# Layer-norm rows of later chunks: a 32x32 transpose and 128-byte runs instead of a scattered store, and normalization one step later

**Profiler page.** How to read it: one execution, slowest core, us unless ns; L and a number is a source line. 1 busy time by engine, 2 the same in 40 slices (tenths; PEclk the granted TensorE clock), 3 DMA queues, 4 the chain that set the end, 5 groups by cost and what they waited for, 6 DMA issues and landing times.

```text
span 1427.5 us, 18280 instructions; the slowest of 8 cores (1406.2 to 1427.5 us)
## 1 busy us (share of the span) xinstructions
PE 1345.1 (94%) x6208; PEld 608.9 (43%) x6208; DVE 776.4 (54%) x710; ACT 678.5 (48%) x730; POOL 181.0 (13%) x334
## 2 busy tenths in 40 slices
PE   3999999938999999997999999999599999999999
PEld 2444444413444444443444444444244444444444
DVE  3763277706557407874537623777354760476623
ACT  2656676600045557870007556866001654777400
POOL 3111001101111111011101111111011111111110
PEclk9999999968999999998999999999799999999999
DMA  9789859985742422657863242457786323222574
GB/s 222 154 181 187 179 101 220 170 92 133 200 148 74 132 87 93 192 66 120 175 205 94 79 144 78 114 169 48 136 184 199 103 76 102 78 78 58 76 127 132
DMA packets 68154, 185.84 MB, mean 130 GB/s; under 512 B 14432, under 2 KB 14432, under 8 KB 68064
## 3 DMA queue, kind: packets, MB, share of 16 engines
q0 software_dynamic: 35328, 100.68, 37.5%
q1 hardware_dynamic: 32736, 83.98, 18.8%
HBM read 197.19 MB, written 34.63 MB: 162 GB/s over the span
## 4 chain that ended last, share of the span: by engine, by line
PE 84%; DMA 7%; another core or an unknown queue 3%; DVE 3%; issue 2%; ACT 1%; SPq 1%; POOL 0%; DVEq 0%; ACTq 0%; POOLq 0%
PE pb L324 83%; DMA ms_s<-rstd 4%; DMA al<-ms_s 2%; DMA xa<-xt 1%; DVE tmp L469 1%; DVE tmp L465 1%; DVE tmp L462 1%; SPq L820 0%; DVE xt_sb L430 0%; DVE tmp L486 0%; SPq L858 0%; ACT tmp L691 0%; ACT tg L667 0%; PE pb L337 0%
## 5 line engine op out<-in xcount | busy, mean ns | idle before, releaser
L324 PE MATMUL pb<-y,ring 128*128 128x512 bf16 x2304 | 497.9, 379 | 0.0
L324 PEld LDWEIGHTS pb<-y,ring 128*128 128x128 bf16 x2304 | 225.4, 98 | 271.8
L324 PE MATMUL pb<-xn,ring 128*128 128x512 bf16 x1536 | 334.3, 380 | 1.3 <-ACT xn L563 1.3
L324 PE MATMUL pb<-xs,ring 128*128 128x512 bf16 x1024 | 228.9, 382 | 7.5 <-DMA ring<-wr 7.4
L324 PEld LDWEIGHTS pb<-xn,ring 128*128 128x128 bf16 x1536 | 150.5, 98 | 182.7 <-issue 3.1
L451 DVE SCALAR_TENSOR_TENSOR tmp<-u,cv,tmp 128x1024 f32<-128x1024 bf16 x96 | 123.3, 1284 | 117.4 <-ACT tmp L618 112.3
L324 PE MATMUL pb<-gg,ring 128*128 128x512 bf16 x768 | 169.0, 379 | 0.0
L324 PE MATMUL pb<-ka,ring 128*128 128x512 bf16 x512 | 123.2, 396 | 48.6 <-DVE tmp L486 48.6
L613 ACT ACTIVATE u<-pb 128x1024 bf16<-128x1024 f32 x48 | 49.3, 1027 | 251.4 <-PE pb L324 251.4
L324 PEld LDWEIGHTS pb<-xs,ring 128*128 128x128 bf16 x1024 | 100.7, 98 | 130.8 <-issue 12.0
L441 DVE SCALAR_TENSOR_TENSOR xs<-xn,cv,sh 128x1024 bf16<-128x1024 bf16 x32 | 41.1, 1285 | 198.0 <-ACT sh L597 197.6
(11 more groups left out here) (72 smaller groups left out, 985.0 us busy)
## 6 DMA issues: line engine op xcount, KB each, us to landing
xa<-x SPq DMA_DIRECT2D x32, 512.0 KB, 8.5
out<-xa SPq DMA_DIRECT2D x31, 512.0 KB, 5.0
xt_sb<-xt SPq DMA_DIRECT2D x27, 512.0 KB, 6.5
ring<-lwi_s POOLq DMA_DIRECT2D x36, 384.0 KB, 3.4
ring<-lwg_s POOLq DMA_DIRECT2D x36, 384.0 KB, 3.4
xt_sb<-x SPq DMA_DIRECT2D x24, 512.0 KB, 4.7
ring<-wo POOLq DMA_DIRECT2D x32, 384.0 KB, 7.7
ring<-wi_s POOLq DMA_DIRECT2D x36, 256.0 KB, 3.0
```

The costliest lines, as they stand in the source:

```text
L324: mm = e.matmul(psum[n % 4][:, h * HT:(h + 1) * HT], w[:, k * 128:(k + 1) * 128], moving(k, h), start=(k == 0), stop=(k == nk - 1))
```

**Timings so far.**

- time, median of 3 runs: 1423.39 us (1419.88 to 1424.97)
- the profiled execution, its own time: 1429.02 us
- span of its slowest core (7): 1427.5 us
- spans of the eight cores: 1406.2 to 1427.5 us
- busy: PE, DVE, ACT, POOL: 94%, 54%, 48%, 13% of the span
- PE waiting for DVE's L486, cores 0 to 7: 50.1, 46.4, 42.5, 47.2, 36.8, 36.5, 54.1, 48.6 us
- one store of 1/std, issue to landing, median of 3: 33.5 us for 4 KB
- one broadcast of a row, issue to landing, median of 6: 6.8 us for 512 KB
- third chunk, end of ACT's roots for j = 6 and 7: 944.1 us
- third chunk, last statistics on DVE (L405) start, take: 949.81 us, 0.21 us
- third chunk, ACT's Tanh for j = 9, 10 (L662) start: 950.47 us, 965.27 us

**Task.**

```python
# x: (8, 4096, 1024) float32; H = 1536
xn = (x - mean(x, -1)) / sqrt(var(x, -1) + 1e-5)
# first branch: gated linear recurrence
gate = xn @ Wg.T;  u = xn @ Wi.T
y = causal_conv4(u) + conv_b
ig = sigmoid(y @ lru_Wi.T + bi);  rg = sigmoid(y @ lru_Wg.T + bg)
alpha = exp(-8 * softplus(lam) * rg);  beta = sqrt(1 - alpha**2 + 1e-6)
h[t] = alpha[t] * h[t-1] + beta[t] * ig[t] * y[t]
b1 = (gelu(gate) * h) @ Wo.T
# second branch: token shift and squared relu
xr = mu_r * xn + (1 - mu_r) * shift(xn);  xk = mu_k * xn + (1 - mu_k) * shift(xn)
b2 = sigmoid(xr @ W_r.T) * (relu(xk @ W_k.T)**2 @ W_v.T)
out = x + b1 + b2
```

**Change tried.** The store of the two sets of scales changes its form. Before, two DMAs wrote `[128, 8]` tiles to DRAM with the partition as the fastest index, so each element of 4 bytes went by itself. Now DVE copies the means into `ms[:, 0:8]`, writes 1/std into `ms[:, 8:16]`, transposes `ms` in blocks of 32x32 into `ms_t`, and four DMAs write 16 partitions of 32 contiguous floats (128 bytes) each. The scales are computed after j = 8 of the recurrence instead of j = 9, and ACT takes their square root after the roots of j = 6 and 7 instead of those of j = 8 and 9. In the tail, the normalization of feature tile 0 moves from step 1 to step 2 (numbered from 0), and all others one step with it; the loads of feature tiles 3 to 7 follow, from steps 1 to 5 to steps 3 to 7.

```diff
@@ vector_program: stats
-                e.wait_ge(d_ms, 32 * (c - 1))
+                e.wait_ge(v_mc, c - 1)
@@ vector_program: scales
         def scales(c):
+            e.wait_ge(v_mv, NB * (c + 1))
+            e.wait_ge(v_tr, c - 1)
+            e.tensor_copy(ms[:, 0:NB], mv[:, 0::2]).then_inc(v_mc, 1)
             e.wait_ge(a_sd, later_set(c))
-            if c == 1:
-                e.wait_ge(g_xtn, NB)
-            e.reciprocal(rstd[:, :], sd[:, :]).then_inc(v_ln, 1)
+            e.reciprocal(ms[:, NB:2 * NB], sd[:, :]).then_inc(v_ln, 1)
+            e.wait_ge(v_mc, c)
+            e.wait_ge(v_ln, later_set(c))
+            e.wait_ge(d_ms, 64 * (c - 1))
+            e.transpose(ms_t[:, :], ms[:, :]).then_inc(v_tr, 1)
@@ vector_program: main loop
-                elif j == 9:
+                elif j == 8:
                     scales(c + 1)
...
-                if not last and 1 <= s < 9:
-                    normalize(c + 1, s - 1)
+                if not last and 2 <= s < 10:
+                    normalize(c + 1, s - 2)
@@ scalar_program
-                if hi == 10 and not last:
+                if hi == 8 and not last:
                     deviation(c + 1)
@@ sync_program: rows
-            e.wait_ge(v_ln, later_set(c))
-            to = ms_d.ap().rearrange("r (b p) -> r p b", p=BT)
-            e.dma_start(to[2 * c], mv[:, 0::2], allow_slow_non_contiguous=True
-                        ).then_inc(d_ms, 16)
-            e.dma_start(to[2 * c + 1], rstd[:, :], allow_slow_non_contiguous=True
-                        ).then_inc(d_ms, 16)
-            e.wait_ge(d_ms, 32 * c)
+            to = ms_d.ap()[2 * c:2 * c + 2, :].rearrange("r (b g q) -> g (r b) q", b=NB, g=4)
+            e.wait_ge(v_tr, c)
+            for g in range(4):
+                e.dma_start(to[g], ms_t[32 * g:32 * g + 2 * NB, :]).then_inc(d_ms, 16)
+            e.wait_ge(d_ms, 64 * c)
             e.wait_ge(v_scan, 12 * (c - 1) + 11)
@@ sync_program: tail
-                if not last and 1 <= s < 6:
-                    load_features(c + 1, s + 2)
+                if not last and 3 <= s < 8:
+                    load_features(c + 1, s)
```

More of the change, by code:

```diff
@@ L147, in build_program @@
     nmr = sb("nmr", [128, NB], F32)
+    ms = sb("ms", [128, 32], F32)
+    ms_t = sb("ms_t", [128, 32], F32)
     pb = stack.enter_context(nc.psum_tensor("pb", [128, 4 * T], F32))
@@ L176, in build_program @@
     v_ln = sem("v_ln")
+    v_mc = sem("v_mc")
+    v_tr = sem("v_tr")
     v_xc = sem("v_xc")
@@ L512, in vector_program @@
         e.memset(xn_tiles(0, 0, ND, 15, 1), 0.0).then_inc(v_ms, 1)
-        e.wait_ge(v_ms, 5)
+        e.memset(ms[:], 0.0).then_inc(v_ms, 1)
+        e.wait_ge(v_ms, 6)
         due = []
```

**Predicted.** The prediction took TensorE to bound the kernel and summed 1423 - 49 - 3 - 9 + 2 = 1364 us; as cores with a shorter wait gain less, it forecast 1366 us, range 1356 to 1382 us.

**Outcome.** Change in run time: -4.1%.

The changed kernel took 1362.59 us (median; 1421.64 us before): a ratio of 0.9585, 95% interval 0.955 to 0.9619, so about 4.1% faster. Medians are of all executions and ratios of the undisturbed ones alone: one of the changed kernel's four took 1587.79 us, with one die at a granted clock of 0.85 to 0.87. The eight cores, which had spread over 21 us, now end within 2 us of each other (1358.7 to 1360.7 us).

The account below looks back on a forecast made before the run.

Parts of the forecast that it names:

- the store's own latency: Third chunk: scales ready at 974.7 us, but the store takes 33.5 us, so VectorE waits for the rows and frees PSUM late.
- its 7 us for a broadcast: Third chunk: after the 33.5 us store, the broadcast of the scales takes 7.3 us more.
- the whole wait would go: TensorE's three waits for a PSUM tile that VectorE frees, one per chunk preparing a successor: all 48.6 us should go.
- four small stores take about 5 us: Even with 5 us for the new stores, values are in DRAM before the eleventh scan ends, near 980 us.
- time lost at a lower clock: TensorE runs slower while restarting after each wait, clock 0.83 against 1.00: 2.9 us lost each time, some 9 us in three.
- The wait for `wr`: First tail, where the scattered store fills the queues: of TensorE's 7.4 us waiting for `wr`, 3 us counted as gain.
- the change's own cost: Set against the gains: 1 us for copy and transpose, plus ScalarE's later Tanh; entered in the sum as 2 us.
- cores whose wait was shorter gain less: Step from the sum of 1364 us to the forecast of 1366 us, for cores with a shorter TensorE wait.
- ScalarE's earlier square root: It waits for the last statistics until 950 us, delaying the next Tanh by 6 us; PSUM tiles still free in time.
- The strongest case for slower: ScalarE's wait delays the gate stage 6 us per chunk while rows stay late behind DMA traffic: 1435 us; slower 0.02.
- the earlier start: The store of the scales starts one recurrence earlier, about 6.5 us, so the broadcast starts near 980 us, not 1009 us.
- the later normalization: Normalization now stands behind the second gated product, so nothing TensorE needs before 1004 us depends on the rows.

**Why the prediction was right.**

The prediction was 1366 us with a range of 1356 to 1382 us; the kernel took 1362.59 us against 1421.64 us before, a ratio of 0.9585 (0.955 to 0.9619).

**The main cause** is the form of the store. The means and 1/std were written to DRAM as 2048 separate elements of 4 bytes per chunk, and two broadcasts brought them back as rows. In the profile of before, 4 KB of them took up to 51.8 us to land. The rows came back too late, and VectorE stood in the first normalization of the tail. Behind it in VectorE's program comes a gated product, which reads a PSUM tile and so frees it for TensorE; it came too late three times, 36 to 54 us in all by core. With nothing but the new form of the store (transpose on VectorE, runs of 128 bytes, everything else at its old place) the kernel took 1363.0 us, the time of the full change, and that wait was gone on all eight cores. That is shown, not argued.

**That the rows were late through the store's own latency** was only half of it. The prediction read the profiled core, where in the third chunk the store took 33.5 us and the broadcast 7.3 us. On four of the other cores the store landed there in 10 to 12 us, and the broadcasts of 512 KB took 21 to 26 us; VectorE still waited 63 to 83 us for the rows, in three times, on every core. With the new form the broadcasts took 6 to 9 us on all cores. So the form cured two delays, of which the prediction named one, and its 7 us for a broadcast was right for the other cores only because the form had changed. Why the broadcasts were slow where the store was quick is open.

**That TensorE bounds the kernel and that the whole wait would go** was right: the wait of 48.6 us on the profiled core became 0, and the page gives no idle time before the `wv` products. In the third tail the broadcast now leaves 0.08 us after the eleventh scan, as forecast; in the first it leaves 5.4 us after it, because the store is slower there. The Trainium skill ("VectorE: DVE Perf Modes", section "The three transpose paths") states that this transpose works on blocks of 32x32 and not across them, which is the form used here. The transpose of 128x32 elements took 0.21 us and the copy, reciprocal and transpose together 0.9 us up to the next instruction, off the path, since in the tail VectorE waited 1.57 us for TensorE before the second gated product.

**That four small stores take about 5 us** was a safe bound in the second and third chunks (1.8 and 2.7 us) and wrong in the first, where the queues are busy with other traffic: 13.5 us. It cost nothing, as the rows still came in time.

**That TensorE would get back time lost at a lower clock** was right, and came to a little more than the 9 us forecast. The granted clock, 0.978 on average on the profiled core before and 0.83 in the stretch with the 16 us of idling, is 1.000 on every core after, and the busy time of the same 6208 matmuls fell by 11.3 us: 7.5 us in the `wv` products, which restart after the three waits, and 2.7 us in the group that holds the `wr` products, where the wait for weights ended; that restart the forecast left out. Full clock is here the 2.4 GHz level; before, the clock fell after TensorE had stood idle and was full again later in the tail. In the third tail the 16 matmuls behind the 16.3 us of waiting took 6.55 us, the next 16 took 3.62 us. The Trainium skill ("TensorE: Matmul & The Clock Gate", section "Part 1: The HAM clock gate") says that idling halves the clock and activity restores it; the traces agree, with 6.55 us against 3.62 us for the same number of matmuls.

**The wait for `wr`, of which 3 us were counted,** went entirely (7.4 us on the profiled core; 0 to 4.1 us on the others). The store was not only late itself, it held up others: with the old store added to the changed kernel as traffic for which no row waits, the kernel took 1379.55 us, 17 us more, and in the first tail of its slowest core the `wr` tiles of 256 KB took 23.2 us instead of 5.3 us. That traffic ran later in the tail than the old store did, so the 17 us are not a share of the gain. The prediction had this term but took it for small. The Trainium skill ("DMA: Bandwidth & Descriptors", section "Rules for kernel authors") states that a non-contiguous last dimension becomes one descriptor per element; the traces agree: the small packets (under 512 B) fell from 14432 to 8576, by 5856, close to the 3 x 2048 elements that went away (3 x 64 runs of 128 bytes took their place).

**The sum.** On the profiled executions 48.6 + 7.4 + 11.3 = 67.3 us went, against spans of 1427.5 and 1360.7 us, 66.8 us apart; so the 2 us counted for the change's own cost are not there. The prediction's sum was smaller, 49 + 3 + 9 - 2 = 59 us, and it took it from the median (1423 us), while the terms came from an execution of 1429 us. The sum was 8 us too small and its starting point 6 us too low; the two errors nearly cancel, so that 1364 us lies within 2 us of the result is in part luck. The step from sum to 1366 us ("cores whose wait was shorter gain less") was not needed: all cores now end at 1359 to 1361 us, each limited by the same products.

**ScalarE's earlier square root** did wait for the last statistics, 18.6 us in three times, 6.4 us at most, as forecast (6 us each), and TensorE did not wait for it. The strongest case for slower, which rested on this wait together with rows that stay late, had no ground. Its 1435 us does not follow from its own terms either: three times 6 us on 1423 us are 1441 us.

**What the two moves gave.** The prediction gave the earlier start about 6.5 us per chunk and used the later normalization as a second safety. With the new store neither was needed: without them the second gated product on the latest core still freed its tile 2.35 us before TensorE wanted it. With the old store, the later normalization alone took 1389.51 us, a ratio of 0.9858 (0.9829 to 0.9887) where the new form alone reached 0.9677; adding the earlier start gave 1392.45 us, 0.987 (0.9833 to 0.9908), no gain that can be measured. In the first tail the old store, issued 4 to 6 us earlier, landed no earlier on the slow cores, and in the third it took 20 to 22 us instead of mostly 10 to 12 us. So with the old store the 6.5 us of the earlier start were not there, which did not show in the result since the form of the store decided. What is open is why that store ends near 278 to 297 us on some cores and near 311 to 319 us on others.

**What to carry to other kernels.**

A few KB written element by element can be the costliest transfer of a kernel: look for small transfers with a long time to landing, and then at what an in-order engine holds back while it waits for them. Change the form of such a transfer before its time; hiding it by reordering recovered less than half of the gain here (1.4% against 3.2%), and starting it earlier nothing that could be measured. Look at more than the slowest core: here the delay sat in the store on one and in the transfer behind it on another. Take the sum of waits and the time they are subtracted from out of the same execution.

**What the runs showed of the hardware.**

- The landing time of the same 4 KB store of 4-byte elements ran from 10 to 52 us by core and chunk in the kernel before, and to 60 us where it was issued earlier. In the first tail its end hardly depended on its start: in the kernel that issued it early, at 259.0 us, it was waited for until 319.0 us, and in one that issued it at its old time, 263.7 us, until 317.8 us. The cause was not found.
- Where that store landed fast (medians of 11 to 12 us), the 512 KB broadcasts behind it took 20 to 22 us (medians); where it took 30 to 34 us, they took 7 to 9 us. With 128-byte runs they took 6 to 9 us on all cores. The cause was not found.
- Small elements slow large transfers beside them, even those issued just before: on the slowest core 512 KB broadcasts from 6.8 to 18.7 us, 256 KB weight tiles from 5.3 to 23.2 us; on four of the eight cores the broadcasts lost no more than a few us. The busy share of the DMA engines does not tell this (94% at 53 GB/s before, 88% at 173 GB/s after in the same stretch); read it beside the GB/s.
- The kernel with 4-byte elements took 1421.64 us beside the changed kernel and 1411.41 us beside the other variants; those with runs of 128 bytes took 1362.59 and 1363.0 us. What made the first two differ was not looked into.
